# Cross-attention with experts: value products in pairs of chunks, the K/V projection in plain fp32, and a written order of work

**Profile.** The page is one execution under the profiler, slowest core; times in us unless marked ns, Lnnn a source line. Parts: engine busy times, 40 slices in busy tenths (PEclk is TensorE's granted clock), DMA queues, the critical chain, the costliest instruction groups (busy, mean ns, idle before and its releaser), DMA issues.

```text
span 1381.2 us, 27336 instructions
## 1 busy us (share of the span) xinstructions
PE 1262.3 (91%) x8836; PEld 838.6 (61%) x8836; DVE 1024.4 (74%) x1835; ACT 738.8 (53%) x1182; POOL 841.3 (61%) x655
## 2 busy tenths in 40 slices
PE   3704999999999999999999999996999999999998
PEld 2401555555555555555555555446888888888886
DVE  8404787878788787878878787647777777777776
ACT  2500777777777777767677776624333333333332
POOL 5311677787777778777777877104555555555554
PEclk9855999999999999999999999996999999999999
DMA  7796254544445454444545444720000000000000
GB/s 206 168 140 124 57 153 119 156 124 140 133 122 157 117 156 124 134 140 122 157 118 156 124 128 146 307 90 1 1 1 0 14 1 1 13 0 0 13 0 13
DMA packets 80198, 133.72 MB, mean 97 GB/s; under 512 B 9694, under 2 KB 68862, under 8 KB 79359
## 3 DMA queue, kind: packets, MB, share of 16 engines
q1 hardware_dynamic: 80164, 133.28, 35.1%
HBM read 110.12 MB, written 23.12 MB: 96 GB/s over the span
## 4 chain that ended last, share of the span: by engine, by line
PE 76%; DVE 8%; DMA 6%; issue 4%; ACT 4%; SPq 1%; POOL 1%; ACTq 0%; POOLq 0%; DVEq 0%
PE stp L688 18%; PE sbk L510 14%; PE obk L495 11%; PE misc L522 9%; PE stp L482 7%; PE obk L674 5%; PE misc L674 4%; DVE maxp L1077 4%; PE misc L532 3%; ACT probs L726 2%; PE stp L594 2%; DMA q_parts<-attn 2%; DMA qst<-q_parts 2%; PE sbk L691 2%; DMA alive_row<-some 1%
## 5 line engine op out<-in xcount | busy, mean ns | idle before, releaser
L1077 DVE TENSOR_REDUCE maxp<-sbk 112x1 f32<-112x512 f32 (+1 forms) x768 | 487.9, 669 | 116.4 <-PE sbk L510 112.0
L726 ACT ACTIVATE probs<-stp 128x896 f32<-128x896 f32 (+1 forms) x384 | 352.0, 918 | 66.1 <-PE stp L482 63.2
L510 PE MATMUL sbk<-kst,qs 109*112 109x512 bf16 (+1 forms) x768 | 305.2, 404 | 56.0 <-POOL qs L868 46.3
L877 POOL TENSOR_TENSOR cxp<-kvin,cxp 128x1024 fp32r<-128x1024 f32 (+1 forms) x96 | 223.4, 2327 | 107.7 <-ACT cxp L752 107.4
L688 PE MATMUL stp<-x2parts,wgup 128*128 (+1 forms) x1248 | 275.5, 370 | 0.7 <-issue 0.7
L944 POOL TENSOR_TENSOR wgup<-wmoe,wgup 128x512 fp32r<-128x512 f32 x106 | 136.8, 1291 | 195.5 <-ACT wgup L815 195.5
L688 PEld LDWEIGHTS stp<-x2parts,wgup 128*128 128x128 f32 x1248 | 236.0, 189 | 22.7 <-issue 1.0
L495 PE MATMUL obk<-probs,vaug 128*32 128x224 f32 (+1 forms) x3072 | 225.1, 365 | 2.4 <-ACT probs L726 0.4
L510 PEld LDWEIGHTS sbk<-kst,qs 109*112 109x112 bf16 x768 | 99.0, 129 | 194.6 <-DVE maxp L1077 116.4
L482 PE MATMUL stp<-qb,kst 109*128 109x224 bf16 (+1 forms) x1536 | 212.1, 260 | 0.7 <-DVE qb L1050 0.7
L522 PE MATMUL misc<-cxp,wkvp 128*128 128x512 f32 (+1 forms) x576 | 194.1, 448 | 19.5 <-POOL cxp L913 16.8
(11 more groups left out here) (123 smaller groups left out, 1395.8 us busy)
## 6 DMA issues: line engine op xcount, KB each, us to landing
kvin<-ctx_tr SPq DMA_DIRECT2D x33, 1500.0 KB, 6.3
kst<-k_parts SPq DMA_DIRECT2D x64, 192.0 KB
k_parts<-kparts SPq DMA_DIRECT2D x64, 128.0 KB, 3.4
kst<-k_parts SPq DMA_DIRECT2D x64, 128.0 KB
kst<-k_parts SPq DMA_DIRECT2D x32, 178.5 KB
qst<-q_parts SPq DMA_DIRECT2D x12, 448.0 KB, 15.5
wmoe<-w_moe SPq DMA_DIRECT2D x2, 2688.0 KB, 20.6
wmoe<-w_moe SPq DMA_DIRECT2D x2, 2304.0 KB, 14.6
```

What stands on the lines that cost most here:

```text
L510: pe.matmul(sbk[u % 2][0:TQ, 0:ks], qs[n][:, q * TQ:q * TQ + TQ], kst[n][:, q // 2, k0:k0 + ks], start=True, stop=True).then_inc(s_ready, 1)
L726: nc.scalar.activation(probs[c % 2][0:ks, :].rearrange("k (a n) -> k a n", a=2), stp[c % 2][0:ks, :, 0:448], ACT.Exp).then_inc(exp_done, 1)
L877: nc.gpsimd.tensor_tensor(dst[1][:, :, 0:ks], src, dst[0][:, :, 0:ks], ALU.subtract) \
L1077: nc.vector.tensor_reduce(maxp[:, q, t:t + 1], sbk[w[1] % 2][0:TQ, 0:THIRD[t][1]], AX_X, ALU.max).then_inc(max_done, 1)
```

**Starting point.**

| what | value |
|---|---|
| time, median of three runs (lowest to highest) | 1384.02 us (1382.91 to 1385.68) |
| the profiled execution: its time, its span | 1383.06 us, 1381.2 us |
| busy in the span: TensorE, VectorE, ScalarE, GpSimd | 91%, 74%, 53%, 61% |
| busy between 400 and 585 us: TensorE, VectorE, ScalarE, GpSimd | 183.24, 147.80, 133.48, 143.20 us of 185.00 |
| granted TensorE clock between 400 and 585 us | 1.00 |
| exponentials between 400 and 770 us (12 a batch) | 184 |
| splitting of the context between 400 and 770 us, 46 thirds: GpSimd, ScalarE | 107.1 us, 46.9 us |

**Task.**

```python
x = x + xattn(layernorm(x), ctx, ctx, mask, Wq, Wk, Wv, Wo)   # x (32, 56, 256), ctx (32, 1500, 256)
x = x + ffn(layernorm(x), ...)                                # 32 experts of 96, top 6, shared expert of 192

# xattn: 16 query heads in 4 groups, head size 16, one K/V head for each group
Q = (query @ Wq) / sqrt(16); K = key @ Wk; V = value @ Wv
scores = einsum('bqghd,bkgd->bghqk', Q, K) + slope[head] * (k - q)   # masked
w = softmax(scores, axis=-1)
out = einsum('bghqk,bkgd->bqghd', w, V).reshape(b, q, 256) @ Wo
```

**Modification.** The value products of two neighbouring chunks are issued together, six pairs a batch, over four probability buffers in place of two. The projection takes the fp32 context and the fp32 weights directly, one matmul for each half and third; the split buffers, their ScalarE and GpSimd instructions and their semaphores are gone. ORDER is a table; the copy of the turned maximum (`qm`) is an entry of its own at the end of a batch, the last pair of a batch comes first in the next, and `u.0` waits for the copy.

```diff
-def batch_order():
-...
-UNITS_BEGIN, UNITS_END, UNITS_BURST = 80, 300, 2
-KV_STEPS = (2, 6, 10)
-END_STEPS, COPY_STEP = (2, 3, 4), 5
-ORDER = batch_order()
+ORDER = [(w.split(".")[0], *map(int, w.split(".")[1:])) for w in """
+    last u.0 o.0 vt.2 st.0 u.1 st.1 u.2 kv.0.0 u.3 st.2 u.4 st.3 pv.0 o.1 u.5 u.6 kv.0.1 u.7 st.4 st.5 u.8 o.2
+    pv.1 u.9 u.10 pv.2 st.6 u.11 vt.0 u.12 st.7 qb u.13 kv.1.0 u.14 u.15 kv.1.1 o.3 u.16 st.8 u.17 pv.3 u.18
+    vt.1 u.19 st.9 u.20 st.10 u.21 kv.2.0 u.22 u.23 kv.2.1 st.11 pv.4 mx qm
+    """.split()]
+NPROB, NPV = 4, NC // 2
...
-        cxp = [[sb(f"cxp{p}{a}", [128, 2, 512], F32R, att) for a in range(2)] for p in range(2)]
-        wkvp = [sb(f"wkvp{a}", [128, 2, 128], F32R, att) for a in range(2)]
...
-        probs = [sb(f"probs{p}", [128, QH], F32, att) for p in range(2)]
+        probs = [sb(f"probs{p}", [128, QH], F32, att) for p in range(NPROB)]
...
-            def values(b, p, c):
-                ks = CHUNK[c][1]
-                if c == 0:
+            def values(b, p, r):
+                if r == 0:
                     pe.wait_ge(o_done, b + 1)
-                if c % 4 == 0:
-                    pe.wait_ge(v_done, 4 * b + VSTEPS[c // 4])
-                pe.wait_ge(exp_done, NC * b + c + 1 + CREDIT)
-                for g in range(G):
-                    mm = pe.matmul(obk[32 * g:32 * g + 32, 0:224], vaug[p][0:ks, c, g, :],
-                                   probs[c % 2][0:ks, g * 224:g * 224 + 224], start=(c == 0), stop=(c == NC - 1))
-                if c == NC - 1:
+                if 2 * r % 4 == 0:
+                    pe.wait_ge(v_done, 4 * b + VSTEPS[2 * r // 4])
+                for c in (2 * r, 2 * r + 1):
+                    ks = CHUNK[c][1]
+                    pe.wait_ge(exp_done, NC * b + c + 1 + CREDIT)
+                    for g in range(G):
+                        mm = pe.matmul(obk[32 * g:32 * g + 32, 0:224], vaug[p][0:ks, c, g, :],
+                                       probs[c % NPROB][0:ks, g * 224:g * 224 + 224],
+                                       start=(c == 0), stop=(c == NC - 1))
+                if r == NPV - 1:
                     mm.then_inc(pv_ready, 1)
...
                 if u == 0:
                     pe.wait_ge(qs_done, b + 1)
+                    if not isinstance(b, int) or b > 0:
+                        pe.wait_ge(qmax_done, b)
...
-                    pe.wait_ge(cx_cut[1], 3 * b + t + 1)
-                for n, (a, z) in enumerate(PARTS):
-                    mm = pe.matmul(misc[:, 0:ks], wkvp[a][:, h, :], cxp[(p + t) % 2][z][:, h, 0:ks],
-                                   start=(h == 0 and n == 0), stop=(h == 1 and n == 2))
+                    if t == 0:
+                        pe.wait_ge(kvin_in[p], 16 * (i + 1))
+                mm = pe.matmul(misc[:, 0:ks], wkv[:, h, :], kvin[p][:, h, k0:k0 + ks], start=(h == 0), stop=(h == 1))
...
-                    elif w[0] == "cx":
-                        k, src, dst, ks, load = after(b, i, p, w[1])
-                        if load:
-                            act.wait_ge(*load)
-                        ...
-                        nc.scalar.copy(dst[0][:, :, 0:ks], src).then_inc(cx_cut[0], 1)
...
-                    k, src, dst, ks, _ = after(b, i, p, t)
-                    pool.wait_ge(cx_cut[0], k + 1)
-                    nc.gpsimd.tensor_tensor(dst[1][:, :, 0:ks], src, dst[0][:, :, 0:ks], ALU.subtract) \
-                        .then_inc(cx_cut[1], 1)
...
+            def take_max(b, p):
                 dve.wait_ge(nmaxT_ready, b + 1)
                 dve.wait_ge(qb_done, b + 1)
                 nc.vector.tensor_copy(qb[p][EXTRA:EXTRA + 3, :], sbkb[EXTRA:EXTRA + 3, 0:QH]) \
```

**Estimate beforehand.** TensorE was taken to bound the 32 batches: net -0.5 us a batch from pairs and projection, another -0.15 from the order, about -21 us in all, plus perhaps 2 at the start; forecast 1361 us, range 1335 to 1386.

**Outcome.** Run time went down by 2.9%.

| | before | after |
|---|---|---|
| time, median (lowest to highest) | 1383.55 us (1382.91 to 1385.68) | 1343.40 us (1342.28 to 1344.83) |
| ratio to before, 95% interval | | 0.9708 (0.9691 to 0.9725) |
| first and last score matmul, start | 137.0 and 899.7 us | 137.7 and 861.3 us |
| one batch in the loop, from one turn of the maximum to the next | 24.2 us | 23.0 us |

The kernel is 40 us faster, 2.9%. From the first score matmul to the last it takes 762.7 us before and 723.6 us after: 39 us, so the gain lies in the loop over batches, and neither the start nor the experts changed.

What follows compares the result with a forecast made beforehand.

Steps and rivals of the forecast that it cites:

- TensorE bounds the batches: Loop over 32 attention batches: TensorE busy in 183.24 of 185.00 us, so its time per batch is what counts.
- Pairing saves 1.4 us of TensorE a batch, 45 us: Value products: six pairs replace twelve visits, each visit costing 0.23 us to enter and leave; saves 1.4 us a batch.
- The fp32 projection adds about 0.9 us a batch, 29 us: Projection: a half takes 0.88 us directly in fp32 against 0.69 to 0.73 in three passes; six halves add about 0.9.
- the relief of ScalarE and GpSimd buys nothing: Projection's splits: ScalarE and GpSimd lose 3 and 7 us a batch, with no time gained from it.
- Neither binds: Batch loop: ScalarE, busy 133.48, and GpSimd, busy 143.20 of 185.00 us, were taken not to limit the batches.
- The new table is worth 0.15 us a batch, 5 us: Batch order: other work between the maximum's steps and dependent scores, plus sooner exponentials, estimated at another -0.15 us a batch.
- The start gives 2 us: Start of the kernel: without its splits it gives perhaps 2 us more.
- The strongest way to the other side: Value products: 0.14 us recurs with every chunk, pairing saves only 0.5 us, order nothing: about 1397 us; slower had 0.19.

**Why the prediction was right, and which of its terms was too small.**

The main cause of the 40 us is that TensorE, which is busy in 99% of the loop before and after, visits the fp32 value products six times a batch in place of twelve, in an order that keeps it fed. With five of the six pairs of the finished kernel taken apart by one other entry between the two chunks, four probability buffers kept, the time went from 1343.4 to 1379.3 us: 36 us for five pairs, so at the same rate about 43 us for six. The projection in plain fp32 is worth 9 us in this same table (1352.3 us with the one from split parts put back), and nothing that can be told apart from zero once one entry of the table is moved (1338.6 us).

The prediction's steps, one by one:

- *TensorE bounds the batches.* Right. Its granted clock stayed at 1.00 and its busy time at 183 to 184 of 185 us; a batch went from 24.23 to 22.98 us, and 1.25 x 32 = 40 us is the whole gain.
- *Pairing saves 1.4 us of TensorE a batch, 45 us.* Right: 43 us at the rate measured with five pairs apart. A visit pays for getting in and out, and the trace after shows a pair holding the engine for 0.90 us where two visits held it for 1.04, with one way in instead of two. The Trainium skill, page "TensorEngine Tiling (Array Packing)", section "Key Properties", says that a change of tiling mode drains TensorE. Value products are the only work of the loop in four tiles of 32 columns side by side, and the starts agree with a price at each change, 0.22 us for a visit. The fp32 type alone is not what costs it: half a projection in plain fp32 on the whole array starts 0.22 us after a unit, as bf16 scores do, and holds TensorE for 0.86 us, no more than its two records of 512 columns need (0.88 by the fp32 query projection, 10.79 us for 28 records of 448 columns). That a drain is the cause was not tested.
- *The fp32 projection adds about 0.9 us a batch, 29 us, and the relief of ScalarE and GpSimd buys nothing.* Right for the projection made alone in the old order: 1413.4 against 1382.2 us, 31 us. In the finished kernel the part on the relief did not hold: with the projection from split parts put back there, the time was 1352.3 us, 9 us more. GpSimd's splits collide with VectorE's scaling of the output, 1.86 in place of 0.38 us, and TensorE waits 0.9 us a batch for the maximum behind it. With the scaling moved the same kernel took 1338.6 us, too close to 1343.4 us to be told apart by the intervals. In four batches with the projection from split parts in which the split gave way in place of the scaling, a batch took 22.43 us against 22.98 in the finished kernel, an estimated 18 us in 32 batches: plain fp32 costs TensorE time in the new order too, and what it buys there is freedom from the collision. "Neither binds" was read from busy shares and missed that a GpSimd instruction can hold up a VectorE one.
- *The new table is worth 0.15 us a batch, 5 us.* This is the term that was mis-sized. From the kernel with only the projection changed (1413.4 us) to the one that also has the table but five pairs apart (1379.3 us) are 34 us; one visit fewer is 7 of them at the rate above, the table (with two more probability buffers) 27, or 0.84 us a batch. In the trace of the former, three starts of TensorE a batch come late, waiting for a maximum or an exponential, by 0.63 us together, 20 us in all; in the trace of the finished kernel scores (0.38 and 0.48 us) and pairs (0.90 us) show no such delay, save for the last pair of a batch. The kernel before has the same three, 0.52 us a batch, behind a busy share of 99%: records last longer than they hold the engine, and hide such waits. The 0.15 us was an estimate without a row behind it, though the starts could have given one.
- *The start gives 2 us.* It gave nothing: the first score matmul starts at 137.0 us before and 137.7 us after.

The parts, +31 us for the projection, -27 for the table and -43 for the pairs, make -39. That they come near the measured -40 is no proof of them, as each was taken on the way from one kernel to the next; what was measured are the steps +31, -34 and -36. Nor are they independent. Pairs alone in the old order made the kernel 8 us slower (1390.1 us), with TensorE idle for 8.5 of 185 us in place of 1.8: the saving was given back in waits for the copied maximum, for exponentials and for maxima. So the table is not an extra beside the pairs; in the old order they gained nothing. The strongest way to the other side, that the price of a visit recurs with each chunk, is ruled out by the 0.90 us.

What stays open: about 7 us of the table's 27 are not tied to single waits, and the share of the two extra buffers in it was not measured. Of the 51 us that pairs lose in the old order (43 expected from the visits, 8 slower; 1.6 us a batch) only 0.9 us a batch are seen as idle time; from start to start, however, five starts a batch come late by 0.27 to 0.51 us, 2.0 us together, where the kernel before has 0.5, so that most of the loss is such waits. A kernel that has the old projection and an order laid out for it was not tried beyond the one moved entry.

**What to carry to other kernels.**

Group the steps of an engine that pay for getting in and out of a mode, and then lay out the order anew: each longer step needs its inputs earlier, and the kernel that grouped without this lost 8 us where 43 were to be had. Read the time that a step holds a pipelined engine from start to start, not from the length of its records or its busy share; here distances that were 0.13 to 0.33 us above the usual ones were waits, and the weight loads showed for what. Before a VectorE instruction that reads two SBUF tiles is placed, look at what GpSimd does at that moment.

**What the runs showed of the hardware.**

- A VectorE product of two SBUF tiles that takes 0.38 us beside an idle GpSimd took 1.86 us when a GpSimd subtraction of 2.22 us had started 0.6 us earlier; it ended 0.24 us after it. In four batches of the same run, with recorded starts as far apart, the product took 0.38 us and the subtraction 3.06. The maxima, which read PSUM, took 0.68 us for 512 columns in the mean of that run and of the kernel after alike.
- In the kernel before, the same product took 0.57 us in the median. In one batch it starts at 511.01 us, 0.32 us before the end of a GpSimd instruction of 1.15 us, and ends 0.25 us after that end.
- Half a projection directly in fp32 held TensorE about 0.13 to 0.17 us longer than three fp32r passes over high and low parts.
- Eight fp32 records of value products, in four groups of 32 columns, held TensorE for 0.52 us, sixteen in a row for 0.90. Taking five pairs apart cost 36 us in 32 batches, 0.22 us for a visit.
